# Context and sum matmuls in groups of four key tiles, in an attention layer with routed experts

**Trace summary.** One profiled execution on the slowest core, in us unless ns is written; L12 is line 12 of the kernel. 1 busy time (PEld: TensorE's weight loads), 2 busy tenths in 40 slices (PEclk: granted clock), 3 DMA queues, 4 the chain that ended last, 5 costly groups with the idle time before them and its releaser, 6 DMA issues.

```text
span 2222.8 us, 36608 instructions; the slowest of 8 cores (2190.7 to 2222.8 us)
## 1 busy us (share of the span) xinstructions
PE 1997.8 (90%) x14652; PEld 808.4 (36%) x14652; DVE 965.0 (43%) x2098; ACT 1266.1 (57%) x1484; POOL 395.2 (18%) x572
## 2 busy tenths in 40 slices
PE   4899798989979997999998798999999999999785
PEld 1344343423323332333333233333454544544221
DVE  3544366646446543343343632323243434343553
ACT  0111354557646675777777765566666666666461
POOL 1000000000111111111111114300222222222440
PEclk9999899999989998999999899999999999999897
DMA  8736444475686988999998946643856944845882
GB/s 137 134 86 132 150 133 135 98 180 134 166 180 142 200 125 152 137 180 157 171 154 148 278 120 217 200 125 88 234 132 150 262 120 124 232 115 138 259 280 86
DMA packets 194762, 355.17 MB, mean 160 GB/s; under 512 B 88096, under 2 KB 121248, under 8 KB 185760
## 3 DMA queue, kind: packets, MB, share of 16 engines
q0 software_dynamic: 63616, 205.66, 40.8%
q1 hardware_dynamic: 130976, 147.16, 26.2%
HBM read 359.02 MB, written 132.12 MB: 221 GB/s over the span
## 4 chain that ended last, share of the span: by engine, by line
PE 64%; DMA 14%; issue 8%; DVE 5%; ACT 4%; POOL 3%; SPq 1%; POOLq 0%; ACTq 0%; DVEq 0%
PE psF L587 10%; PE psS L613 10%; PE psC L634 9%; PE psF L691 8%; PE psF L579 6%; DMA k_sp<-kst 6%; PE psR L643 5%; PE psF L702 4%; PE psF L670 4%; ACT pt L1224 3%; PE psF L597 3%; DMA xo<-x_own 3%; DMA xs_d<-xnb,sl_i 2%; DMA v_sp<-vst 1%; POOL yb L1404 1%
## 5 line engine op out<-in xcount | busy, mean ns | idle before, releaser
L1224 ACT ACTIVATE pt<-psS,nsh 128x1024 bf16<-128x1024 f32 (+13 forms) x1280 | 1168.3, 955 | 575.1 <-PE psS L615 562.5
L613 PE MATMUL psS<-qc,ring 64*128 64x512 bf16 (+13 forms) x1280 | 411.2, 348 | 41.6 <-ACT pt L1224 35.0
L615 PE MATMUL psS<-qc,ring 64*128 64x512 bf16 (+13 forms) x1280 | 411.7, 349 | 0.0
L634 PE MATMUL psC<-pt,ring 128*64 128x512 bf16 (+13 forms) x2560 | 352.5, 355 | 56.6 <-DVE pt L848 55.2
L587 PE MATMUL psF<-wqkv,xr 128*128 128x512 bf16 x1024 | 248.1, 389 | 37.8 <-DVE kst L821 35.5
L579 PE MATMUL psF<-xr,wqkv 128*128 128x512 bf16 x1024 | 243.3, 385 | 7.0 <-DVE wqkv L760 4.4
L643 PE MATMUL psR<-pt,ones_bf 128*32 128x512 bf16 (+13 forms) x2560 | 232.5, 353 | 0.0
L613 PEld LDWEIGHTS psS<-qc,ring 64*128 64x128 bf16 x1280 | 104.4, 93 | 295.4 <-issue 167.1
L821 DVE TENSOR_TENSOR kst<-psF,rb 128x512 bf16<-128x512 f32 x128 | 87.2, 685 | 231.2 <-PE psF L579 162.8
L634 PEld LDWEIGHTS psC<-pt,ring 128*64 128x64 bf16 x2560 | 92.3, 108 | 244.8 <-issue 202.2
L587 PEld LDWEIGHTS psF<-wqkv,xr 128*128 128x128 bf16 x1024 | 92.9, 99 | 158.3 <-DVE kst L821 37.9
(11 more groups left out here) (188 smaller groups left out, 1936.5 us busy)
## 6 DMA issues: line engine op xcount, KB each, us to landing
ring<-k_sp SPq DMA_DIRECT2D x80, 512.0 KB, 6.4
ring<-v_sp SPq DMA_DIRECT2D x80, 512.0 KB, 8.8
xr<-x_ch POOLq DMA_DIRECT2D x32, 1024.0 KB, 11.7
yr_d<-st POOLq DMA_DIRECT2D x96, 256.0 KB
k_sp<-kst SPq DMA_DIRECT2D x64, 256.0 KB, 11.4
v_sp<-vst SPq DMA_DIRECT2D x32, 512.0 KB, 10.4
xs_d<-qc POOLq DMA_DIRECT2D x24, 512.0 KB, 7.9
xo<-x_own SPq DMA_DIRECT2D x16, 512.0 KB, 11.5
```

The lines of the kernel that those rows point to most:

```text
L613: t.matmul(psS[u % 2][:, n0:512], ring[pc % 4][0:64, 0, kc:kc + 128], qc[i][0:64, hp, n0:512], start=True, stop=True, tile_position=(0, 0))
L615: t.matmul(psS[u % 2][:, 512 + n0:1024], ring[pc % 4][64:128, 0, kc:kc + 128], qc[i][64:128, hp, n0:512], start=True, stop=True, tile_posi ...
L634: t.matmul(psC[64 * h:64 * h + 64, n0:512], ring[pc % 4][:, 1, vc + 64 * h:vc + 64 * h + 64], pt[u % NPT][:, h, n0:512], start=(kt == 0), ...
L1224: s.activation(pt[u % NPT][:, :, n0:512], psS[u % 2][:, :].rearrange("p (h n) -> p h n", h=2)[:, :, n0:512], AF.Exp, scale=0.125, bias=nsh ...
```

**Timings so far.**

| | us |
|---|---|
| three timed runs, median | 2305.0 (2243.94 to 2316.53) |
| profiled execution, its time | 2224.56 |
| profiled execution, span of its slowest core | 2222.8 |
| TensorE busy in it | 1997.8 (90%) |
| ScalarE busy | 1266.1 (57%) |
| VectorE busy | 965.0 (43%) |
| mean granted TensorE clock of the cores | 0.966 to 0.971 |

**Reference program.**

```python
xn = layernorm(x)                       # x: (2, 8192, 1024)
x = x + attention(xn) + ffn(xn)

# attention: 16 heads of 64, causal
q, k, v = xn @ Wq, xn @ Wk, xn @ Wv
scores = where(causal, q @ k.T / sqrt(64), -inf)
out = softmax(scores) @ v @ Wo + bo

# ffn: 8 experts of width 512, top 2 by sigmoid gate, and a shared expert of width 1024
for e in range(8):
    out += where(row chose e, mlp_e(xn) * wmean_e, 0)
out += mlp_shared(xn)                   # mlp: silu(x @ gw.T) * (x @ uw.T) @ dw.T
```

**Modification.** Context and sum matmuls are done for four units at a time (PU = 4): one P step behind every fourth score pair, sixteen matmuls, for units g-5 to g-2 where g is the unit whose scores were issued last. Fills come only behind odd units: freely behind the last unit of each four, and ahead of P, behind the second, only where the plan is a fill or more behind its target. The WO steps weigh 20 instead of 9, so more units lie between two of them, and a gap of 30 stands ahead of the first. The first ring pieces are loaded one by one during the lead of the first block. The load of the next own tile (OX) stands directly behind the store of the one before (NS). The loads that round the expert weights to bf16 (PR) begin in chunk 4 instead of chunk 9, and the RQ steps are merged evenly with the others.

```diff
@@ -23,6 +23,7 @@
 EXP_SHIFT = 2.0
 LN_EPS = 1e-5
 NPT = 6
+PU = 4
 BLOCKS = 4
 NT = 128
 
@@ -63,7 +64,7 @@
 
 
 WEIGHT = {"CMG": 2, "CM": 8, "ST": 5, "SL": 2, "RB": 2, "K": 8, "V": 8, "Q": 9, "BC": 2, "RK": 1, "WM": 1,
-          "SG": 8, "SU": 8, "SD": 8, "RG": 8, "RD": 4, "WO": 9, "GAP": 1}
+          "SG": 8, "SU": 8, "SD": 8, "RG": 8, "RD": 4, "WO": 20, "GAP": 1}
 
 
 def weight(s):
@@ -73,7 +74,7 @@
 
 
 ZF_N = [0, 0, 0, 0, 0, 0, 2, 2, 5, 5, 5, 5, 0, 0, 0, 0]
-PR_N = [0, 0, 0, 0, 0, 0, 0, 0, 0, 6, 12, 12, 22, 22, 22, 24]
+PR_N = [0, 0, 0, 0, 2, 4, 6, 6, 8, 8, 10, 10, 16, 16, 16, 18]
 N_RQ = 24
 N_RO = 54
 
@@ -140,8 +141,17 @@
 def ln_steps(ts):
     L = []
     for t in ts:
-        L += [("LN", t), ("NS", t)] + ([("OX", t + 1)] if t < 15 else [])
+        L += [("LN", t), ("NS", t)]
     return L
+
+
+def with_loads(L):
+    out = []
+    for s in L:
+        out.append(s)
+        if s[0] == "NS" and s[1] < 15:
+            out.append(("OX", s[1] + 1))
+    return out
 
 
 def merge(*lists):
@@ -160,13 +170,8 @@
         b = c // 4 - 1
         L += ln_steps(range(4 * b + 2 * (c % 4) - 2, 4 * b + 2 * (c % 4)))
     R = [("PR", n) for n in range(sum(PR_N[:c]), sum(PR_N[:c + 1]))]
-    if c == 8:
-        L += [("RQ", 0, n) for n in range(N_RQ)]
-    if c == 10:
-        L += [("RQ", 2, n) for n in range(N_RQ)]
-    if c == 15:
-        L += [("RQ", 1, n) for n in range(N_RQ)]
-    return merge(L, Z, R)
+    Q = [("RQ", {8: 0, 10: 2, 15: 1}[c], n) for n in range(N_RQ)] if c in (8, 10, 15) else []
+    return merge(L, Z, R, Q)
 
 
 def stage_fills(c0):
@@ -235,7 +240,7 @@
     if ts[0] == 0:
         for t in range(3):
             L += [("GY", t), ("BL", t)]
-        L += [("FD", 0)]
+        L += [("GAP", 30), ("FD", 0)]
     for t in ts:
         L += [("WO", t, 0)]
         if t < 15:
@@ -251,7 +256,7 @@
     P += [("CMG",)] + [("XS", "own", 0, j) for j in range(4)]
     P += [("ST", "own", 0), ("SL", "own", 0), ("VR", "own", 0), ("DG", 0), ("RB", 0), ("CM", 0)]
     P += stage_fills(0)
-    fills = [stage_fills(4), stage_fills(8), stage_fills(12) + after_fills(),
+    fills = [with_loads(stage_fills(4)), with_loads(stage_fills(8)), with_loads(stage_fills(12) + after_fills()),
              ffn_fills() + out_fills(list(range(12)))]
     frac = [1.0, 1.0, 0.88, 0.97]
     nkl = 0
@@ -259,14 +264,14 @@
     u = 0
     pend = []
 
-    def load_pieces():
+    def load_pieces(limit=len(PIECES)):
         nonlocal nkl
-        while nkl < len(PIECES):
+        while nkl < limit:
             i, hp, q = PIECES[nkl]
             if nkl >= 4:
                 pi, ph, pq = PIECES[nkl - 4]
                 lastu = UIDX[(pi, ph, 16 * pq + 15)]
-                if donep <= lastu // 2:
+                if donep <= lastu // PU:
                     return
             if 4 * q + 4 > stored:
                 return
@@ -279,8 +284,8 @@
         k = 0
         if i == 0:
             lead = 0
-            load_pieces()
             while lead < 88:
+                load_pieces(1 + int(lead) // 24)
                 lead += weight(F[k])
                 P.append(F[k])
                 k += 1
@@ -297,7 +302,7 @@
             acc += wu[n]
             target = rest * min(1.0, acc / (tot * frac[i]))
             burst = 0
-            while k < len(F) and (cum + 0.5 * weight(F[k]) <= target):
+            while g % 2 and k < len(F) and (cum + (0.2 if g % 4 == 3 else 1.2) * weight(F[k]) <= target):
                 if weight(F[k]) == 0:
                     burst += 1
                     if burst > 3 and i < 3 and acc < tot * 0.97 and acc > tot * frac[i]:
@@ -310,11 +315,11 @@
                     stored = s[1] + 1
             if pend and pend[0][0] <= g:
                 P.append(pend.pop(0)[1])
-            if g % 2 == 0 and g >= 4:
-                p = (g - 4) // 2
+            if g % 4 == 1 and g >= 5:
+                p = (g - 5) // 4
                 P.append(("P", p))
                 donep = p + 1
-                li, lh, lk = UNITS[2 * p + 1]
+                li, lh, lk = UNITS[4 * p + 3]
                 if lk == 16 * (li + 1) - 1:
                     bl = li * 8 + lh
                     P.append(("C", bl))
@@ -327,7 +332,7 @@
             k += 1
         load_pieces()
     nu = len(UNITS)
-    P += [("M", nu - 2), ("M", nu - 1), ("P", nu // 2 - 2), ("P", nu // 2 - 1), ("C", 31), ("BC", 31)]
+    P += [("M", nu - 2), ("M", nu - 1), ("P", nu // 4 - 1), ("C", 31), ("BC", 31)]
     P += [("N", 31, m) for m in range(5)]
     for t in range(12, 16):
         P += [("WO", t, 0), ("WO", t, 1), ("YS", t)]
@@ -617,15 +622,15 @@
                     .then_inc(M["s_pe"], 1)
             elif kind == "P":
                 p = step[1]
-                i, hp, kt0 = UNITS[2 * p]
+                i, hp, kt0 = UNITS[PU * p]
                 last = 16 * (i + 1) - 1
-                t.wait_ge(M["e_a"], 2 * p + 2)
-                if is_diag(2 * p + 1):
-                    t.wait_ge(M["m_v"], MIDX[2 * p + 1])
+                t.wait_ge(M["e_a"], PU * p + PU)
+                if is_diag(PU * p + PU - 1):
+                    t.wait_ge(M["m_v"], MIDX[PU * p + PU - 1])
                 if kt0 == 0 and (i or hp):
                     t.wait_ge(M["ce_v"], 3 * (8 * i + hp))
-                for k in range(2):
-                    u = 2 * p + k
+                for k in range(PU):
+                    u = PU * p + k
                     kt = kt0 + k
                     pc = PIDX[(i, hp, kt // 16)]
                     n0 = unit_n0(u)
@@ -634,12 +639,12 @@
                         t.matmul(psC[64 * h:64 * h + 64, n0:512], ring[pc % 4][:, 1, vc + 64 * h:vc + 64 * h + 64],
                                  pt[u % NPT][:, h, n0:512], start=(kt == 0), stop=(kt == last),
                                  tile_position=(0, 64 * h), skip_group_check=True)
-                for k in range(2):
-                    u = 2 * p + k
+                for k in range(PU):
+                    u = PU * p + k
                     kt = kt0 + k
                     n0 = 0 if kt == 1 else unit_n0(u)
                     for h in range(2):
-                        g = 2 * k + h
+                        g = 2 * (k % 2) + h
                         ins = t.matmul(psR[32 * g:32 * g + 32, n0:512], ones_bf[:, 0:32],
                                        pt[u % NPT][:, h, n0:512], start=(kt < 2), stop=(kt >= last - 1),
                                        tile_position=(0, 32 * g), skip_group_check=True)
@@ -850,7 +855,7 @@
             elif kind == "C":
                 bl = step[1]
                 i, hp = bl // 8, bl % 8
-                v.wait_ge(M["p_pe"], UIDX[(i, hp, 16 * i + 15)] // 2 + 1)
+                v.wait_ge(M["p_pe"], UIDX[(i, hp, 16 * i + 15)] // PU + 1)
                 if bl:
                     v.wait_ge(M["cx_v"], bl)
                 v.tensor_copy(rp[:, 0, :], psR[:, :]).then_inc(M["ce_v"], 1)
@@ -1218,7 +1223,7 @@
                 n0 = unit_n0(u)
                 s.wait_ge(M["s_pe"], u + 1)
                 if u >= NPT:
-                    s.wait_ge(M["p_pe"], (u - NPT) // 2 + 1)
+                    s.wait_ge(M["p_pe"], (u - NPT) // PU + 1)
                 elif u == 0:
                     s.wait_ge(M["cm_v"], 6)
                 s.activation(pt[u % NPT][:, :, n0:512],
@@ -1432,7 +1437,7 @@
                         sy.wait_ge(M["vs%d" % b], 16 * 4 * (i + 1))
                 if pc >= 4:
                     pi, ph, pq = PIECES[pc - 4]
-                    sy.wait_ge(M["p_pe"], UIDX[(pi, ph, 16 * pq + 15)] // 2 + 1)
+                    sy.wait_ge(M["p_pe"], UIDX[(pi, ph, 16 * pq + 15)] // PU + 1)
                 for k, sp in ((0, k_sp), (1, v_sp)):
                     sy.dma_start(out=ring[pc % 4][:, k, :],
                                  in_=bass.AP(sp, hp * 128 * S + q * 2048, [[S, 128], [1, 2048]]))\
```

**Predicted.** TensorE was taken as the bound, busy 1997.8 of 2222.8 us. Gains of 77, 25 and 15 us less a 30 us loss sum to -87 us; from 2244 us it predicted 2150 us, between 2085 and 2225.

**Outcome.** Slower: a run takes 0.76% more time than it did.

Timed side by side in 20 runs each, the kernel before took 2235.07 us (median) and the changed one 2254.59 us; the ratio is 1.0076, with a 95% interval of 1.0053 to 1.0098. Some executions of both kernels run with one die at a lower granted clock and take longer (one of the changed kernel took 2322.37 us, with 0.893 to 0.904 on one die); the ratio leaves them out, and by their length 2316.53 and 2305.0 us among the first three times of the kernel before are such. The profiled execution took 2261.32 us, with a span of 2259.5 us on its slowest core (2222.8 before).

The account below looks back on a forecast made before the run.

Parts of the forecast that it names:

- Fewer changes of kind: On TensorE, three fewer changes between kinds of matmul per four, 0.08 us each over 320 fours: 77 us gained.
- The score pair that waits: Second score pair behind P waits about 0.2 us for exponentials where no fill stands ahead: 30 us lost.
- Masks and slower: P needs the newest exponential's mask; all 128 diagonal fours stop 1.7 us, 218 us for 55: 2345 us; slower chance 0.06.
- Own-tile load: VectorE, ahead of masks, waits for the own-tile load held behind ring loads; loading it earlier gains 25 us.
- The tail: In the last 72 us, TensorE busy for 42.12, spread output tiles give back some 15 us.

**Why the prediction was wrong: the saving came, but the masks stood behind the fills' read-outs.**

The prediction was 2150 us, between 2085 and 2225, from 2244 us for the kernel before; measured side by side, the kernel before took 2235.07 us and the changed one 2254.59.

**The main cause.** A unit is one key tile for one pair of heads; a four is the group of four units whose context and sum matmuls are now done together; a fill is a lot of other matmuls (a projection, an expert's product) that is put between units. In the changed kernel the context and sum matmuls of a four come right behind the next score pairs, and they need the masks of the last two units of the four. In VectorE's list these masks stand behind the read-out of the fill that runs in between, and VectorE can't read a fill out before TensorE has finished it. So on the diagonal TensorE finishes the fill, issues two score pairs and stops, while VectorE first reads the fill out (0.69 or 0.75 us) and then does masks whose exponentials had ended during the fill. Stops under 3 us of context matmuls for a mask came to 71 us in 63, against 13 us in 28 before. Moving those masks ahead of the fill in the list, with no other edit, took the ratio to the kernel before from 1.0076 to 0.9626 (0.9559 to 0.9693): a loss of 0.8% became a gain of 3.7%, and one short mask stop was left.

The Trainium skill's page "TensorE: Matmul & The Clock Gate", section "Architectural detail: the array is 16× 32×32, not 1× 128×128", states that the queues of ScalarE and VectorE are strict first in, first out. The traces agree: VectorE sat idle for 3.24 us ahead of a read-out with masks behind it whose exponentials had ended 0.9 us before that read-out began.

**Fewer changes of kind, 77 us: it came, its size in part by luck.** The prediction took 0.08 us for a change from one kind of matmul to another, three fewer for each of 320 fours, 960 in all. TensorE's busy time on the slowest core fell by 76.0 us, from 1997.8 to 1921.8, and with the fours and their fill rule alone by 72.0. The price is borne out: in the trace before, a change takes 0.31 or 0.32 us from start to start, by the median of each of its six sorts, and a score pair behind a score pair 0.23. The count is not: by the tile that each matmul writes, the changes fell from 2791 to 1600, by 1191; the fills, too, now stand in 350 lots instead of 587. At 0.08 us that would be 95 us; the busy time was counted at a lower granted clock (0.949 against 0.968), and how much that took back was not separated. What the saving is worth in time is less sure: with the masks moved, the whole change against its other parts alone is 0.9626 / 0.9949 = 0.9675, some 72 us of 2228, but with those parts at the 1.6% that they were worth beside the fours it is about 49 us, and either number also contains what the move took from stops that were there before the fours. The page "TensorEngine Tiling (Array Packing)" of the Trainium skill, section "Key Properties", states that changing the tiling mode drains the engine; it gives no price. The trace fits it, with 0.23 us from score pair to score pair and 0.31 us from score pair to context matmuls; that a drain is what takes the 0.08 us is not shown.

**The score pair that waits, 30 us: near.** The prediction had the second score pair behind a four's matmuls wait for an exponential. Stops of score matmuls for an exponential rose from 35.0 to 57.0 us, by 22.0. The prediction counted this wait alone as what the fours lose.

**Masks and slower, 2345 us: the right suspect, left out of the sum.** The strongest way to slower was that the fours need the newest mask. It was priced by the mean of all stops, 1.7 us, which four stops of 6.6 to 14.7 us had pulled up, and put at a chance of 0.06, instead of being given a likely size in the sum. What failed is that step: the sum put the wait for the masks at nothing, and nothing was said of where they stand in VectorE's list. The list of steps showed it before any run: a mask is put in two units late, and the fill goes between. After the change the mask stops are 67 and come to 106 us, and the 63 short ones have a mean of 1.1 us. That this is a matter of order more than of slack was shown by the two edits: with the fours one unit later, so that their newest unit was as old as with pairs, 78 short mask stops of 65 us stayed, at a ratio of 0.9867; with the masks moved they went.

**Own-tile load, 25 us: wrong.** The prediction took the long mask stops for VectorE's waits for loads of the core's own row tiles, which the change issues earlier. VectorE waited 37.9 us for own tiles before and 2.0 us after. But TensorE's stops of 3 us and more come to 116 us after the change and came to 120 us before. Of the four long mask stops of before only one (6.59 us) stood behind an own tile; one was behind the store of K (VectorE waited 9.06 us for it), and the two longest (14.06 and 14.69 us) behind loads of the output tiles, as these rows of VectorE's timeline in the kernel before show:

```profile
2065.95 1.28 DVE L1177 SCALAR_TENSOR_TENSOR yb<-yb,coef,yb 128x1024 f32<-128x1024 f32 x1 [14.42 <-DMA yb<-base_d]
...
2172.20 1.28 DVE L1177 SCALAR_TENSOR_TENSOR yb<-yb,coef,yb 128x1024 f32<-128x1024 f32 x1 [5.60 <-DMA yb<-base_d]
```

After the change VectorE waits as long as before for stores of K (66.5 us in 6 waits, 65.2 in 6 before), and the longest mask stop stands behind one of them:

```profile
504.53 0.69 DVE L826 TENSOR_TENSOR kst<-psF,rb 128x512 bf16<-128x512 f32 x1 [16.09 <-DMA k_sp<-kst]
```

**The tail, 15 us: not found.** Spread output tiles were to fill gaps at the end. In the last 72 us TensorE is busy for 43.22 us, before for 42.12. All the parts other than the fours, alone, measured a ratio of 0.9949 (0.9926 to 0.9972), some 11 us, where the prediction had 40 for own-tile loads and tail.

**The clock takes a share.** The granted clock of the slowest cores was 0.968 before, 0.949 with the change and 0.962 with the masks moved. A long stop shows how it is lost. These stretches of the changed kernel are from around the 14.70 us stop that ended at 505.57 (the number behind the five engines is the granted clock):

```profile
485.00:490.00 5.00, 4.42 (x33) 1.50 (x32) 1.40 (x4) 3.85 (x4) 0.80 (x1) 1.00 1.06 229
490.00:495.00 5.00, 0.87 (x7) 0.11 (x4) 0.00 (x0) 1.67 (x3) 0.59 (x1) 0.92 0.96 218
495.00:500.00 5.00, 0.00 (x0) 0.00 (x0) 0.00 (x0) 0.00 (x0) 0.00 (x0) 0.50 1.07 321
...
507.00:509.00 2.00, 2.00 (x15) 0.40 (x14) 0.00 (x0) 0.33 (x1) 0.00 (x0) 0.50 0.09 33
509.00:511.00 2.00, 2.00 (x6) 0.70 (x5) 0.00 (x0) 1.09 (x2) 0.00 (x0) 0.50 0.00 0
511.00:513.00 2.00, 1.22 (x8) 0.27 (x6) 1.02 (x2) 0.83 (x2) 0.57 (x1) 0.93 0.00 0
```

The clock falls to 0.50, the 1.2 GHz level, while the engine stands, and a fill that took 1.90 us ahead of the stop takes 3.11 us behind it:

```profile
488.56 1.90 PE L584 MATMUL psF<-xr,wqkv 128*128 128x512 bf16 x8
...
508.80 3.11 PE L584 MATMUL psF<-xr,wqkv 128*128 128x512 bf16 x8
```

How much of the 0.8% is stops and how much slower matmuls behind them was not separated: what removes the stops gives back both.

**What stays open.** The two halves of the change do not add up: the fours with their fill rule alone measured 1.0239, the other parts alone 0.9949, the whole 1.0076. Which of the other parts helps the fours was not tried, nor were the fours without their fill rule, nor the masks moved in the kernel before.

**What to carry to other kernels.**

When work on one engine is put in larger groups, look up, for each thing that the group needs from another engine, what stands ahead of it in that engine's own list; a small operation behind the read-out of a long one is as late as the long one, however early its data are ready. Put the small operation in the list where its data become ready, not where its user once stood: here one moved step was worth 4.5% (0.9626 against 1.0076). And size a rival from the short, frequent stops and the few long ones apart, since their mean describes neither.

**What was unexpected of the hardware.**

A change from score pairs to context matmuls costs TensorE about 0.08 us (0.31 against 0.23), small enough to pass for noise in one row; with 1191 fewer changes of all sorts, TensorE was busy for 76 us less. And VectorE's waiting cost nothing here where it waited early: with the masks moved it waited 140.0 us for exponentials ahead of a mask instead of 75.4, and the kernel was 4.5% faster.
